# Five batches' row statistics on ScalarE, constant products on TensorE at the start, weight and quantising steps in other pairs

**Profile.** The page is one execution under the profiler, slowest core; times in us unless marked ns, Lnnn a source line. Parts: engine busy times, 40 slices in busy tenths (PEclk is TensorE's granted clock), DMA queues, the critical chain, the costliest instruction groups (busy, mean ns, idle before and its releaser), DMA issues.

```text
span 1114.7 us, 23701 instructions
## 1 busy us (share of the span) xinstructions
PE 1018.7 (91%) x8270; PEld 697.1 (63%) x8270; DVE 878.6 (79%) x1868; ACT 694.1 (62%) x1851; POOL 762.8 (68%) x936
## 2 busy tenths in 40 slices
PE   3559997969999999999999999999998987989998
PEld 1126665647666667666676666676665764657666
DVE  7888887747888778777777777777778667989995
ACT  2148886636666666666666666666665645757774
POOL 3446665848776778777787777787775535767884
PEclk9879999989999999999999999999999998989999
DMA  8532444232432332334323323323332100000011
GB/s 268 165 92 90 132 137 133 86 104 86 110 110 88 103 107 86 91 104 125 90 87 110 96 91 103 107 86 91 101 104 63 34 1 1 20 20 20 20 39 39
DMA packets 99701, 98.70 MB, mean 89 GB/s; under 512 B 13312, under 2 KB 95360, under 8 KB 98944
## 3 DMA queue, kind: packets, MB, share of 16 engines
q1 hardware_dynamic: 99584, 97.19, 28.5%
HBM read 56.25 MB, written 40.90 MB: 87 GB/s over the span
## 4 chain that ended last, share of the span: by engine, by line
PE 71%; DVE 15%; issue 4%; ACT 4%; DMA 3%; POOL 2%; SPq 1%; DVEq 0%; ACTq 0%; POOLq 0%
PE bank L1572 22%; PE bank L1670 12%; PE bank L1656 12%; PE bank L1687 6%; PE bank L1643 6%; PE bank L1644 5%; PE bank L1645 2%; PE bank L1853 2%; DVE arena L1453 2%; PE bank L1799 2%; DMA arena<-in_weights 1%; ACT arena L804 1%; DVE nm L1423 1%; DMA scr<-arena 1%; DVE nm L1295 1%
## 5 line engine op out<-in xcount | busy, mean ns | idle before, releaser
L615 POOL TENSOR_SCALAR arena<-arena,rc 128x128 f32<-128x128 f32 (+3 forms) x512 | 276.6, 561 | 221.9 <-DVE rc L1303 219.5
L804 ACT ACTIVATE arena<-bank,nm 128x256 f32<-128x256 f32 (+3 forms) x512 | 268.4, 527 | 107.0 <-DVE nm L1295 95.7
L1295 DVE TENSOR_REDUCE nm<-bank 128x1 f32<-128x256 f32 (+3 forms) x512 | 230.0, 480 | 97.9 <-PE bank L1645 94.2
L1656 PE MATMUL bank<-ident,arena 128*128 128x128 f32 x1280 | 217.8, 278 | 25.6 <-DVE arena L1310 21.6
L1656 PEld LDWEIGHTS bank<-ident,arena 128*128 128x128 f32 x1280 | 145.1, 142 | 63.9 <-DVE arena L1310 37.8
L812 ACT ACTIVATE arena<-bank 128x512 f32<-128x512 f32 (+3 forms) x256 | 111.4, 435 | 78.5 <-PE bank L1656 78.2
L1643 PE MATMUL bank<-arena 128*128 128x256 f16 (+3 forms) x512 | 148.6, 303 | 9.2 <-ACT arena L804 8.7
L1644 PE MATMUL bank<-arena 128*128 128x256 f16 (+3 forms) x512 | 154.5, 302 | 0.0
L1670 PE MATMUL bank<-arena 128*64 128x512 f32 (+3 forms) x1024 | 152.2, 439 | 0.0
L1310 DVE COPY arena<-bank 128x512 f32<-128x512 f32 (+3 forms) x256 | 124.0, 485 | 21.3 <-PE bank L1656 16.9
L1670 PEld LDWEIGHTS bank<-arena 128*64 128x64 f32 x1024 | 67.9, 137 | 94.9 <-issue 73.3
(11 more groups left out here) (162 smaller groups left out, 2251.0 us busy)
## 6 DMA issues: line engine op xcount, KB each, us to landing
arena<-scr SPq DMA_DIRECT2D x320, 128.0 KB, 2.7
scr<-arena SPq DMA_DIRECT2D x256, 128.0 KB, 1.7
arena<-in_weights SPq DMA_DIRECT2D x5, 1024.0 KB, 7.5
x_sb<-in_x SPq DMA_DIRECT2D x8, 512.0 KB, 9.4
out<-x_sb SPq DMA_DIRECT2D x16, 256.0 KB, 2.1
xscr<-arena SPq DMA_DIRECT2D x12, 256.0 KB, 3.0
xsh<-xscr SPq DMA_DIRECT2D x6, 256.0 KB, 3.7
xsl<-xscr SPq DMA_DIRECT2D x6, 256.0 KB, 4.2
```

Of the source, the lines that this page charges most:

```text
L615: last = pool.tensor_scalar(pr[slot][:, OFF[i]:OFF[i + 1]], pr[slot][:, OFF[i]:OFF[i + 1]], rc[:, slot, i:i + 1], 1.0, ALU.mult, ALU.mult)
L804: act.activation(pr[slot][:, OFF[i]:OFF[i + 1]], s_tile[i], ACT.Exp, bias=nm[:, slot, i:i + 1], accum_out=sm[:, slot, i:i + 1]).then_inc(e ...
L1295: dve.tensor_reduce(nm[:, slot, i:i + 1], s_tile[i], AX.X, ALU.max, negate=True).then_inc(max_done, 1)
L1656: last = pe.transpose(banks[5 + h][:, (i - j) * P:(i - j + 1) * P], pr[2 * par + h][:, OFF[i] + j * P:OFF[i] + (j + 1) * P], ident[:])
```

**Starting point.**

| what | value |
|---|---|
| median of 3 runs | 1115.85 us (1114.79 to 1117.35) |
| the profiled execution's own time | 1116.49 us |
| its span | 1114.7 us |
| TensorE (PE) busy | 1018.7 us, 91% |
| VectorE (DVE) busy | 878.6 us, 79% |
| ScalarE (ACT) busy | 694.1 us, 62% |
| GpSimd (POOL) busy | 762.8 us, 68% |
| PE busy in 0 to 80 us | 36.1 us |
| granted PE clock, 30 to 40, 40 to 60, 60 to 80 us | 0.66, 0.83, 0.74 |
| PE busy in 235 to 240 us | 0.00 us |
| granted PE clock, 235 to 240, 240 to 245, 245 to 250 us | 0.75, 0.50, 0.72 |
| PE busy in 300 to 800 us | 499.6 us |

**Reference program.**

```python
x = L0_attn_x                                   # (8, 512, 256) float32
xn = layernorm(x)
x = x + attention(xn, Wq, bq, Wk, bk, Wv, bv, Wo, bo) + ffn(xn, weight_int8, weight_scale, bias)
xn = layernorm(x)
x = x + gated_compare(xn, left, right, threshold, gate_bias) + channel_mix(xn, W_r, W_k, W_v, mu_r, mu_k)

def layernorm(x, eps=1e-5):                     # over the 256 columns of each row
    m = mean(x); v = var(x)
    return (x - m) / sqrt(v + eps)
# attention: 16 heads of 64, rotary embedding, causal softmax over 512 keys, projection Wo
def ffn(x, weight_int8, weight_scale, bias):
    x_scale = max(abs(x).max() / 127.0, EPS)    # one maximum over all eight batches
    x_int8 = clip(round(x / x_scale), -128, 127)
    return (x_int8 @ weight_int8.T) * x_scale * weight_scale.T + bias
```

**Change tried.** Statistics of batches 3 to 7 are made by ScalarE (a sum of the rows, a sum of squares about the mean) in rings -5 to -2, where VectorE made them in rings -4 to -2; batch 0 is normalised by ScalarE. TensorE gets products of two constant tiles, whose result is not used, before the first projection and in rings -4 and -2. VectorE makes the low parts of the keys' weights ahead of the maximum of the value weights and of the statistics of batch 1; the low part of the value weights and the inverse roots go to ring -1. The low parts of Wo move from the ends of rings 7 to 10 to the inside of rings 8 and 10, quantising from rings 7 and 8 to the end of 7 and to ring 9, the first feed-forward and output projections from rings 9 to 11 to rings 10 and 11. The maxima of the second layer's weights move from rings 11 to 14 to rings 13 to 16, what follows them two rings back also, and the four parts of the second layer's root from two rings to four. The order of the loads at the start changes too.

```diff
...
                     for e in range(2):
                         sp.dma_start(bcol[h * HL:(h + 1) * HL, :, a, e], b4[:, :, h // 2, c, e],
                                      allow_slow_non_contiguous=True).then_inc(b_loaded, 16)
+            load_rows(3)
+            load_rows(4)
             sp.dma_start(wst_v, weights_d[:, C_V:C_O]).then_inc(wv_loaded, 16)
-            load_rows(1)
-            load_rows(2)
+            for b in (1, 5, 2, 6, 7):
+                load_rows(b)
             sp.dma_start(w8st, w8_d.bitcast(i32)).then_inc(c_loaded, 16)
-            load_rows(3)
-            sp.dma_start(wst_r, weights_d[:, C_O:C_LR]).then_inc(wo_loaded, 16)
             sp.dma_start(thr[:], thr_d.partition_broadcast(P)).then_inc(c_loaded, 16)
             sp.dma_start(gate[:], gate_d.partition_broadcast(P)).then_inc(c_loaded, 16)
-            for b in range(4, NB):
-                load_rows(b)
+            sp.dma_start(wst_r, weights_d[:, C_O:C_LR]).then_inc(wo_loaded, 16)
             def store_columns(b):
                 if not 2 <= b < NB:
...
-            def normal_rows(b, half):
+            def normal_rows(b, tiles):
+                act.wait_ge(roots_done, 2 if b > 0 else 1)
                 after(act, amax_done, b - 1)
                 after(act, xt1_done, KT * (b - 1))
-                for c in range(2 * half, 2 * half + 2):
+                for c in tiles:
                     t = b * NT + c
-                    last = act.activation(xn1[b % 2][:, c, :], x_sb[:, t, :], ACT.Identity, bias=nbx[:, t:t + 1], scale=nw3[:, 0, t:t + 1])
-                last.then_inc(xn1_done, 1)
+                    act.activation(xn1[b % 2][:, c, :], x_sb[:, t, :], ACT.Identity, bias=nbx[:, t:t + 1],
+                                   scale=nw3[:, 0, t:t + 1]).then_inc(xn1_done, 1)
+            def row_sums(b):
+                tiles, base = range(b * NT, b * NT + NT), (2 * NT + 2) * (b - 3)
+                all_tiles = slice(b * NT, b * NT + NT)
+                act.wait_ge(x_loaded[b], 16)
+                for t in tiles:
+                    act.activation(xn1[1][:, t % NT, :], x_sb[:, t, :], ACT.Identity, accum_out=nw3[:, 1, t:t + 1]).then_inc(act_step, 1)
+                act.wait_ge(act_step, base + NT)
+                act.activation(nbx[:, all_tiles], nw3[:, 1, all_tiles], ACT.Copy, scale=-1.0 / D).then_inc(act_step, 1)
+                act.wait_ge(act_step, base + NT + 1)
+                for t in tiles:
+                    act.activation(xn1[1][:, t % NT, :], x_sb[:, t, :], ACT.Square, bias=nbx[:, t:t + 1],
+                                   accum_out=nw3[:, 2, t:t + 1]).then_inc(act_step, 1)
+                act.wait_ge(act_step, base + 2 * NT + 1)
+                act.activation(mv3[:, all_tiles, 0], nw3[:, 1, all_tiles], ACT.Copy, scale=1.0 / D).then_inc(act_step, 1)
+                act.activation(mv3[:, all_tiles, 1], nw3[:, 2, all_tiles], ACT.Copy, scale=1.0 / D).then_inc(act_stats, 1)
             def weights_high(g, done):
...
             act.wait_ge(rows_mm, 1)
             act.activation(fbow[:], ob[:, 0:D], ACT.Copy)
             act.activation(wsxw[:], ob[:, D:2 * D], ACT.Copy).then_inc(fb_done, 1)
+            normal_rows(0, range(NT))
             for k in range(KT):
                 columns_high(0, k)
             act.wait_ge(setup_done, 1)
...
             def later_weights(n):
-                if n == 1 - AHEAD:
+                if n == -AHEAD:
+                    row_sums(3)
+                    row_sums(4)
+                elif -AHEAD < n < 3 - AHEAD:
+                    row_sums(n + AHEAD + 4)
+                elif n == 3 - AHEAD:
+                    row_sums(7)
                     act.wait_ge(c_loaded, 16 * 3)
                     act.activation(w8[:], w8st.rearrange("p (k c w) -> p k c w", k=KT, w=2)[:, :, :, 0], ACT.Copy).then_inc(w8_done, 1)
-                elif n == 3 - AHEAD:
                     act.wait_ge(setup_done, 2)
                     weights_high(G_V, wv_hi)
                 elif n in (6, 7):
...
                     for c in (2 * n - 12, 2 * n - 11):
                         part = slice(c * SQ, (c + 1) * SQ)
                         act.activation(wh[:, C_O:C_LR][:, part], wst_r[:, part], ACT.Copy, scale=inv[:, G_O:G_O + 1]).then_inc(wo_hi, 1)
-                elif 22 <= n < 22 + NG - G_L:
+                elif 24 <= n < 24 + NG - G_L:
                     act.wait_ge(setup_done, 4)
-                    weights_high(G_L + n - 22, wr_hi)
+                    weights_high(G_L + n - 24, wr_hi)
             def high_e(f):
...
                 pt_whole(n, 1)
                 exps(n + 1, 0, e, (3,))
                 if 0 <= n < NB - 1:
-                    normal_rows(n + 1, 0)
+                    normal_rows(n + 1, (0,))
+                pt_whole(n, 2)
+                exps(n + 1, 1, e, (1,))
                 if 1 <= n < NB:
                     columns_high(n, 1)
-                pt_whole(n, 2)
-                exps(n + 1, 1, e, (1, 0, 2))
+                if 0 <= n < NB - 1:
+                    normal_rows(n + 1, (1,))
+                exps(n + 1, 1, e, (0, 2))
                 pt_whole(n, 3)
                 exps(n + 1, 1, e, (3,))
                 later_weights(n)
                 if 0 <= n < NB - 1:
-                    normal_rows(n + 1, 1)
+                    normal_rows(n + 1, (2, 3))
             for n in range(-AHEAD, NR + 1):
                 ring(n)
...
             def row_maximum(b):
-                dve.wait_ge(xn1_done, 2 * b + 2)
+                dve.wait_ge(xn1_done, NT * (b + 1))
                 dve.tensor_reduce(amax[:, b:b + 1], xn1[b % 2], AX.XY, ALU.max, apply_absolute_value=True).then_inc(amax_done, 1)
             def columns_low(b, k):
...
             bias_rows()
             row_sums(0)
             inverse_roots(slice(0, 1), 0)
-            dve.wait_ge(roots_done, 1)
-            normal_rows(0, xn1[0], xn1_done, 2)
             dve.wait_ge(wqk_loaded, 32)
             weight_maximum(slice(G_Q, G_V))
             for k in range(KT):
...
                     dve.wait_ge(r1_done, NPH)
                     normalised(0)
                 elif n == -AHEAD:
+                    pairs_low(G_K, 0)
+                    pairs_low(G_K, 1)
+                elif n == 1 - AHEAD:
                     dve.wait_ge(wv_loaded, 16)
                     weight_maximum(slice(G_V, G_O))
                     row_sums(1)
-                    pairs_low(G_K, 0)
-                    pairs_low(G_K, 1)
-                elif n == 1 - AHEAD:
+                elif n == 2 - AHEAD:
+                    over_partitions(1, 1)
                     row_sums(2)
-                    row_sums(3)
-                    over_partitions(1, 1)
-                elif n == 2 - AHEAD:
-                    row_sums(4)
-                    row_sums(5)
+                elif n == 3 - AHEAD:
                     weight_scale(slice(G_V, G_O), 1)
                     dve.tensor_scalar(bvs[:], vec[:, V_BV:V_BV + NP], inv[:, G_V:G_V + 1], None, ALU.mult)
-                elif n == 3 - AHEAD:
-                    row_sums(6)
-                    row_sums(7)
-                    weights_low(G_V, (wv_hi, 1), wv_lo)
-                    inverse_roots(slice(1, NB), 1)
             def low_part(c):
...
                 if n == NB - 1:
                     dve.wait_ge(amax_done, NB)
                     dve.tensor_reduce(xmax1[:], amax[:], AX.X, ALU.max).then_inc(xm_done, 1)
-                elif n == 18:
+                elif n == 8:
+                    low_part(0)
+                elif n == 9:
+                    quantise(0, 1)
+                elif n == 10:
+                    low_part(2)
+                elif n == 20:
                     column_maximum(slice(G_L, NG), 4)
-                elif 23 <= n < 23 + NG - G_L:
-                    weights_low(G_L + n - 23, (wr_hi, n - 22), wr_lo)
-                elif n == NR - 6:
-                    roots(slice(0, (NB - 2) * NT), 2, (0,))
-                elif n == NR - 5:
-                    roots(slice(0, (NB - 2) * NT), 2, (2,))
+                elif 25 <= n < 25 + NG - G_L:
+                    weights_low(G_L + n - 25, (wr_hi, n - 24), wr_lo)
             def second_gap(n):
-                if n == 0:
+                if n == -1:
+                    weights_low(G_V, (wv_hi, 1), wv_lo)
+                elif n == 0:
                     part_maximum(0)
                     part_maximum(1)
                 elif n == 1 or n == 2:
...
                     column_maximum(slice(G_O, G_L), 2)
                     weight_scale(slice(G_O, G_L), 2)
                     dve.tensor_tensor(sc_vo[:], sc[:, G_V:G_V + 1], sc[:, G_O:G_O + 1], ALU.mult)
+                elif n == 8:
+                    low_part(1)
+                elif n == 9:
+                    quantise(0, 2)
+                elif n == 10:
+                    low_part(3)
+                elif 13 <= n < 17:
+                    if n == 13:
+                        dve.wait_ge(wr_loaded, 16)
```

(127 more changed lines are left out.)

1 line of the change is left out of this document (removed).

**After the run.** The edit saved 3.1% of the run time.

| what | before | after |
|---|---|---|
| median | 1116.6 us (4 runs) | 1082.19 us (1081.11 to 1083.06, 4 runs) |
| ratio, with its 95% interval | | 0.9691 [0.9675, 0.9707] |
| span of the profiled execution | 1114.7 us | 1079.3 us |
| PE busy | 1018.7 us, 91% | 1019.6 us, 94% |
| DVE busy | 878.6 us | 869.1 us |

The account below looks back on a forecast made before the run. The prediction took VectorE to bound the start and TensorE to be busy all the time from 300 to 800 us. Its sum was 1116 - 10 (start) - 12 (ring 11) - 1 (spreading) = 1093 us, range 1086 to 1102 us.

Parts of the forecast that it names:

- the third term of the sum: Rings 7 to 10 and near the end: spreading quantising, low parts and the root removes short VectorE peaks, 1 us.
- The two large terms: The start of the kernel, 10 us saved, and ring 11 with its wait for the second layer's weights, 12 us saved.
- Start, predicted 10 us: Before the first scores: less statistics work on VectorE and a higher clock save 10 us, with some possibly lost to ScalarE.
- five batches take 9.1 us off VectorE's list, and that lies on the path: At the start, statistics of five batches leave VectorE, all ahead of the first maximum of the scores: 9.1 us.
- ScalarE was forecast to need 20 to 28 us: At the start, 40 statistics operations and small steps cost ScalarE 20 to 28 us; first exponentials reached near 55 us.
- The clock's share: At the start, constant products hold the clock up, saving 2 us for one or two blocks of six projection matmuls.
- Ring 11, predicted 12 us: In ring 11 VectorE's whole 9.8 us wait for the second layer's weights goes; the clock gives about 2 us more.
- Spreading, predicted 1 us: Rings 7 to 10 and near the end: quantising, low parts and the root spread out, fewer short VectorE peaks, 1 us.

**Why the prediction was wrong.**

The forecast was faster, by 23 us; the kernel became 34 us faster (1116.6 to 1082.19 us, ratio 0.9691). The step that failed is the third term of the sum, "spreading quantising, low parts and the root takes short VectorE peaks out of rings 7 to 10 and near the end: 1 us". The stretches that it stood for gained 6.7 us at pairs 58 and 59 and about 2 us in rings 7 to 11 beside the wait for the weights. Another 2.9 us, in pairs 0 to 7, had no term. The two large terms had the right causes and came out near their sizes, the first partly by luck: the clock gave back 2.8 us more than forecast, and 3.1 us that had no term were lost beside GpSimd.

**The main cause of the measured outcome.** VectorE's waits and its long list at the start no longer hold TensorE up. Two places make up two thirds of the gain, and a third place more than half of the rest:

- VectorE no longer waits in ring 11 for the load of the second layer's weights. With the maxima back in ring 11 the wait returned (10.6 us), the granted clock fell to 0.50 behind it, and ring 11 grew by 11.0 us; the kernel took 1093.64 us.
- The start is 12.1 us shorter in the profiled executions (10.7 to 11.3 us in four other traces with the same code up to there). With the statistics of five batches back on VectorE the kernel took 1091.41 us, 9.2 us more. Without the constant products it took 1086.98 us, 4.8 us more.
- The operations of the second layer's root (one over the root of the variance) left the part of the ring in which GpSimd runs its rotation, 6.7 us between the starts of pairs 58 and 60. The exact old places weren't tried alone. With the whole root in that part again, one piece in each of four pairs, these two pairs lost 5.0 us and pair 61 another 1.0 us; the kernel took 1090.42 us.

**Start, predicted 10 us, measured 12.1.** The step "five batches take 9.1 us off VectorE's list, and that lies on the path" held: 9.2 us by the medians. ScalarE was forecast to need 20 to 28 us and to reach the first exponential near 55 us; it needed 4.4 us a batch, 22 us, and reached it at 50.80 us. It ended last there: VectorE began the first maximum at 47.05 us. The clock's share was put at 2 us, "for one or two such blocks"; the run without constant products gives 4.8 us. The first weight maximum began at 12.32 us before, when its load landed, and at 10.39 to 12.40 us in the kernels of this study, since that load's landing varies and VectorE no longer normalises batch 0 until 11.9 us. The other way goes a cost that the forecast put at nothing: the inverse roots of the first layer's statistics, at the end of ring -1, run beside GpSimd's operations and take 5.94 us, where they took 2.82 us, so 3.1 us are lost on the path to pair 0. The landing of the load and the clock of single blocks (the same six matmuls took 1.71 or 2.57 us in traces of the same code) leave the terms of the start uncertain by 1 or 2 us. The order of the loads and of VectorE's other early steps wasn't run alone.

**Ring 11, predicted 12 us, measured 11.0.** The wait and the clock behind it are worth what was said. Between the traces of before and after ring 11 became only 9.3 us shorter, as it took over projections from rings 9 and 10 (14.6 us, where the next ring takes 13.1 us).

**Spreading, predicted 1 us.** The root's twelve operations on 24 elements a partition were priced as short ones. In the kernel before, six of them, at the head of rings 58 and 59, take 0.89 to 1.33 us each, because GpSimd runs its rotation there, back to back, and each lasts until a GpSimd operation ends. They delay the maxima and transposes by about 3 us, TensorE waits 1.9 us in each of the two rings, and the granted clock falls to 0.66 to 0.71 for the next 5 us. "Over four pairs" isn't what helped most: with two parts in each of two pairs, but later in the ring, where the rotation is nearly over, the two pairs took only 1.3 us longer than in the changed kernel (the kernel took 1085.48 us, the other part of the difference lying at the start and behind pair 60), against 5.0 us with one part a pair beside the rotation. The Trainium skill, page "SBUF — State Buffer", section "Who interferes with whom", says that a VectorE instruction with two inputs in SBUF contends with a GpSimd instruction that reads SBUF, and that this contention is an exclusive lock. The trace agrees for the operations with two such inputs: 0.18 us alone, 1.08 to 1.33 us beside GpSimd operations of 1.17 to 1.28 us. A wait of this kind stands in the profile only as busy time, which is why no list of waits named it.

**Pairs 0 to 11.** From pair 1 to pair 6 each ring is 0.3 to 0.7 us shorter; there the change moves the second half of the columns' low parts behind a transpose copy and two maxima, and splits the rows' normalisation on ScalarE. This wasn't run alone and stays a reading of the traces. Of the 13.15 us of pairs 7 to 12 the maxima hold 11.0 and the places of quantising and low parts 1.1 us (1084.5 us with them put back alone); the last 1 us is open. VectorE waited 1.8 us for a broadcast maximum in ring 8 of the kernel before. That wait didn't return with the old places: the transfer was issued 3.65 us ahead of VectorE's reading there, and 2.0 us ahead of the wait in the kernel before.

**What to carry to other kernels.**

Price a short VectorE operation by what GpSimd does at that moment, not by its size: a chain of dependent short operations costs one GpSimd operation each, and three such operations a few microseconds later in the ring took 1.1 us instead of 3.7. This holds for the new place of a step as well: the change took the second layer's root out of GpSimd's way and put the first layer's roots into it, for 3.1 us. An idle stretch of TensorE is often paid twice, once as the wait and once at the lower clock behind it (with the 10.6 us wait ring 11 grew by 11.0 us though TensorE stood still for only 8.9), and products that keep the engine busy while it waits at the start were worth 4.8 us here. A reader of a queue that is served in order should stand behind the place where the queue can have reached the load, whatever the engine itself could do earlier.

**What the runs showed of the hardware.**

A VectorE wait for SBUF beside GpSimd shows as a longer instruction, never as idle time: 1.19 us for 24 elements a partition, with 0.03 to 0.04 us between it and its neighbours. GpSimd's operations beside it weren't longer for it (1.28 us, and 1.27 us for the same one with no such operation beside it in the changed kernel); three in a row held three VectorE operations, one each. After 9.4 us without a matmul TensorE was granted 0.50, its lower level of 1.2 GHz, and six matmuls took 2.56 us instead of 1.29. After shorter waits the same code can go either way. Behind a wait of 1.9 us at pair 58 six matmuls took 2.54 us in the kernel before and 1.29 us with the root back beside the rotation; behind the wait of 2.3 us near the last pair the clock stayed at 1.00 in the changed kernel and fell to 0.82 and 0.70 in two other traces. A clock that falls or holds so is worth 1 to 2 us from one execution to the next.
